# Macaron block on one Trainium2 core: where two splits, the second layer norm's transposes and three waits stand in the attention loop

## What was changed

Five places are edited. ScalarE's two splits of sequence b+2 (for b of 1 to 5) go from slots 6 and 8 to slots 8 and 10; in slot 10 the second stands before `oT_copy` and `ln2`. For b of 1 to 6 the second layer norm's transposes go directly behind `max_T`, and `xT_copy` goes between the two transfers of the maxima. For b = 0 the second of these transfers goes one slot later on ScalarE, and VectorE's `combine(0, 3)` goes behind `max_low`. The load of the rows for that combine goes ahead of 13 bias rows in the DMA queue. For b = 7, `zero_scatter(1)` goes behind the layer norm's `rstd_of` on GpSimd, and a wait ahead of it goes.

```diff
@@ SyncE (DMA queue)
                 if b == 0:
                     sp.dma_start(grow, pairs(0, 2)).then_inc(g_landed, 16)
+                if b + 3 < B:
+                    sp.wait_ge(comb[0], 4 * (b + 1))
+                    sp.dma_start(grow, pairs(0, b + 3)).then_inc(g_landed, 16)
+                if b == 0:
                     sp.wait_ge(rows_landed[1], 16 * 13)
                     for j in range(13):
                         bias_row(2, j)
-                if b + 3 < B:
-                    sp.wait_ge(comb[0], 4 * (b + 1))
-                    sp.dma_start(grow, pairs(0, b + 3)).then_inc(g_landed, 16)
@@ GpSimd
                 if b == B - 1:
                     pool.wait_ge(s2_full, 16 * b + 7)
                     scatter2(b - 2, [2 * b - 3])
-                    pool.wait_ge(s2_full, 16 * b + 12)
-                    zero_scatter(1)
...
                     rstd_of(2, b - 1, 2 * b - 2, TB)
+                if b == B - 1:
+                    zero_scatter(1)
@@ ScalarE
                     attention_exp(b, s)
+                    if s == 12 and b == 0:
+                        max_row(1, 1)
...
-                    if s == (6 if b else 11) and b + 2 < B:
+                    if s == (8 if b else 11) and b + 2 < B:
                         part(b + 2, 0)
                     if s == 7 and b >= 1:
                         aT_copy(b - 1)
-                    if s == (8 if b else 12) and b + 2 < B:
+                    if s == (10 if b else 12) and b + 2 < B:
                         part(b + 2, 1)
...
                     if s == (max_slot(b) if b else 11) and b + 1 < B:
                         max_high(b + 1)
                         max_row(b + 1, 0)
-                        max_row(b + 1, 1)
-                    if s == 13 and b >= 1:
+                        if b:
+                            xT_copy(2, b - 1, xT, psD[:, 0:N])
+                            max_row(b + 1, 1)
+                    if s == 13 and b == B - 1:
                         xT_copy(2, b - 1, xT, psD[:, 0:N])
@@ VectorE
-                    if s == (9 if b else 11) and b + 3 < B:
+                    if s == 9 and b >= 1 and b + 3 < B:
                         combine(0, b + 3)
...
                     if s == 12 and b == 0:
+                        combine(0, b + 3)
                         normalize(b, 0)
@@ TensorE
-                    if s == 13 and b >= 1:
+                    if s == (max_slot(b) if b + 1 < B else 13) and b >= 1:
                         pe.wait_ge(att_done, 4 * b + 2)
                         ln_T(2, b - 1, lambda t: xn2[:, (b - 1) % 2, t, 0:D], psD)
```

## The computation

```python
def ffn(x):
    scores = softmax(xt @ router_w, axis=-1)
    expert_weights, expert_idx = top_k(scores, 2)
    h = gelu(einsum('td,edf->tef', xt, w1)) * einsum('td,edf->tef', xt, v1)
    y = einsum('tef,efd->ted', h, w2)
    return sum(expert_weights * take_along(y, expert_idx)) + bias

def attn(x):
    q, k = rotary(q), rotary(k)
    attn = einsum('bhqd,bhkd->bhqk', q, k) * SCALE + alibi
    w = softmax(attn, axis=-1)
    return einsum('bhqk,bhkd->bhqd', w, v) @ proj_w.T + proj_b

x = x + 0.5 * ffn(layernorm(x))
x = x + attn(layernorm(x))
x = x + 0.5 * ffn(layernorm(x))
```

## The kernel as it stood

| | |
|---|---|
| time, median of three runs | 481.85 us (478.38 to 483.63) |
| the profiled execution: own time, span | 485.28 us, 483.5 us |
| TensorE, VectorE, ScalarE, GpSimd busy | 86%, 63%, 49%, 50% |
| mean granted TensorE clock | 0.951 |
| span from 236 to 260 us (sequence 3 for the most part) | TensorE 20.34 us busy of 24.00, VectorE 17.45, ScalarE 13.56, GpSimd 11.06 |
| `xT_copy` of the second layer norm (L801), in sequence 3 | 0.38 us |
| transfers of the maxima (L930) to landing, median | 2.3 us |

### Profiler output for the unedited kernel

One profiled execution on the slowest core, in us unless ns is written; L12 is line 12 of the kernel. 1 busy time (PEld: TensorE's weight loads), 2 busy tenths in 40 slices (PEclk: granted clock), 3 DMA queues, 4 the chain that ended last, 5 costly groups with the idle time before them and its releaser, 6 DMA issues.

```text
span 483.5 us, 11942 instructions
## 1 busy us (share of the span) xinstructions
PE 416.9 (86%) x3959; PEld 354.1 (73%) x3959; DVE 302.6 (63%) x909; ACT 234.6 (49%) x568; POOL 242.4 (50%) x342
## 2 busy tenths in 40 slices
PE   1999997999999787889797989889768999999880
PEld 0888886989999664667575667667538999989880
DVE  3777978356676582776677586756515675444662
ACT  3744452444534555453656555556534444545331
POOL 7677788555643232332726253524421767774341
PEclk9999998899999997998999899999967999999897
DMA  8981120334442233020303011210021222325322
GB/s 222 301 117 56 50 88 19 86 73 112 94 103 65 59 70 90 17 72 14 99 15 87 26 51 41 61 31 15 23 83 34 71 77 75 105 74 149 98 74 79
DMA packets 52640, 37.21 MB, mean 77 GB/s; under 512 B 5890, under 2 KB 49634, under 8 KB 52450
## 3 DMA queue, kind: packets, MB, share of 16 engines
q1 hardware_dynamic: 47142, 25.52, 21.9%
q0 software_dynamic: 4784, 10.54, 6.5%
q10 hardware_dynamic: 656, 0.40, 0.4%
HBM read 14.98 MB, written 12.96 MB: 58 GB/s over the span
## 4 chain that ended last, share of the span: by engine, by line
PE 31%; issue 12%; POOL 10%; DVE 8%; ACT 6%; DMA 5%; SPq 3%; ACTq 2%; POOLq 0%; DVEq 0%
POOL yp L554 6%; PE bank L1717 5%; PE bank L1571 4%; DVE nm L1333 3%; PE bank L1674 3%; PE bank L1683 3%; PE bank L1704 3%; ACT stage L937 3%; PE bank L1553 2%; PE bank L1564 2%; PE bank L1555 2%; PE bank L1554 2%; ACTq L930 2%; DMA yp<-scr,dest 2%; DVE scr L1325 1%
## 5 line engine op out<-in xcount | busy, mean ns | idle before, releaser
L554 POOL DMA_INDIRECT yp<-scr,dest x77 | 75.0, 974 | 90.9 <-ACT scr L830 80.9
L1333 DVE TENSOR_REDUCE nm<-bank 128x2 f32<-128x512 f32 x128 | 83.7, 684 | 31.4 <-PE bank L1683 30.8
L937 ACT ACTIVATE stage<-bank 128x512 f32<-128x512 f32 x128 | 73.5, 596 | 55.6 <-PE bank L1683 52.1
L1209 DVE TENSOR_TENSOR scr<-bank,scr 128x352 f32<-128x352 f32 x77 | 43.0, 559 | 49.3 <-ACT scr L843 48.1
L1683 PE MATMUL bank<-near_slopes,near_ints 96*128 96x64 bf16 x1024 | 73.5, 194 | 0.0
L1683 PEld LDWEIGHTS bank<-near_slopes,near_ints 96*128 96x128 bf16 x1024 | 66.6, 99 | 7.4
L1571 PE MATMUL bank<-wd,scr 128*128 (+1 forms) x462 | 65.5, 279 | 1.3 <-ACT scr L823 1.3
L1553 PE MATMUL bank<-wu,xbT 128*128 x154 | 58.4, 379 | 5.8 <-DVE scr L1209 3.2
L823 ACT ACTIVATE scr<-bank 96x128 f32<-96x128 f32 x77 | 21.1, 273 | 84.0 <-DVE scr L1192 82.6
L1571 PEld LDWEIGHTS bank<-wd,scr 128*128 128x128 f32 (+1 forms) x462 | 58.8, 195 | 1.8 <-issue 1.7
L1674 PE MATMUL bank<-qk_rows 126*128 126x256 bf16 x256 | 49.4, 278 | 6.6 <-DVE nm L1333 4.9
(11 more groups left out here) (225 smaller groups left out, 802.5 us busy)
## 6 DMA issues: line engine op xcount, KB each, us to landing
qk_rows<-lev SPq DMA_DIRECT2D x96, 64.0 KB
scr<-xs SPq DMA_DIRECT2D x77, 64.5 KB
stage<-yp SPq DMA_DIRECT2D x8, 256.0 KB, 4.1
scr<-yp SPq DMA_DIRECT2D x6, 256.0 KB, 3.2
stage<-in_w SPq DMA_DIRECT2D x8, 176.0 KB, 4.0
stage<-in_v SPq DMA_DIRECT2D x8, 176.0 KB, 5.4
xs<-qk_rows SPq DMA_DIRECT2D x3, 451.5 KB, 11.1
yp<-scr,dest POOLq DMA_INDIRECT x77
```

The source lines that it names most:

```text
L554: nc.gpsimd.indirect_dma_start(out=yp[PHASE[n]][:, :], out_offset=bass.IndirectOffsetOnAxis(ap=dest[:, n:n + 1], axis=0), in_=ysb[:, n % Y ...
L937: nc.scalar.activation(probs[:, g % RING, kt, 2 * (hp % 2):2 * (hp % 2) + 2, :], psS2[(b * 16 + j) % 3][:, :].rearrange("p (h n) -> p h n" ...
L1333: nc.vector.tensor_reduce(nm[:, qt, 2 * hp:2 * hp + 2], psS1[i % 2][:, :].rearrange("p (h n) -> p h n", h=2), AX.X, ALU.max, negate=True). ...
```

## On the chip

The kernel now needs 1.1% more time.

The changed kernel takes 487.96 us in the median (485.01 to 490.42) against 482.52 us before: ratio 1.0114, 95% interval 1.0073 to 1.0156, about 5.5 us slower. The prediction was 495 us with a range from 486 to 502 us. The profiled execution has a span of 487.6 us at a mean granted clock of 0.942 (before: 483.5 us at 0.951).

What follows compares the result with a forecast made beforehand. Each attention sequence was taken to end on the maxima's chain, transposed, copied and sent, while TensorE idles. The terms, 14 + 0.4 - 1.5 - 0.5 = +12.4 us, plus 1 us for the clock, gave 495 us, range 486 to 502.

Steps and rivals of the forecast that it cites:

- The gain of the later split: First split in slot 8: the projection behind it no longer starts late, 1.00 us in each of five sequences.
- The stall: ScalarE idle before the second layer norm: maxima's copy and both transfers 2.4 us later in each of sequences 1 to 5.
- The copy between the two transfers: The 0.38 us copy between the maxima's transfers adds 0.4 us in each of sequences 1 to 6.
- Sequence 0: Most of a 2.9 us stall of ScalarE goes; 1.5 us gained, since the next layer norm ends the stretch.
- the end of attention: Last sequence: layer norm's 3.8 us wait goes, but second feed-forward loads still wait for zeros; about 0.5 us gained.
- A lower clock behind idle stretches: Idle stretches may lower TensorE's clock a little, costing another 1 us.
- The two small gains: Gains of 1.5 us in sequence 0 and about 0.5 us in the last sequence.
- The strongest counter-case: Slot 10's stall absorbed by slack of the exponentials, only gains count: 472 us; faster by over 1% given 0.10.

## Looking back

### Why the kernel became slower, by less than half of what was predicted

The main cause of the measured outcome (482.5 to 488.0 us, ratio 1.0114) is that ScalarE's second split of q and k was moved from slot 8 to slot 10, in front of the second layer norm. GpSimd's program makes that norm's rstd only behind its last split step, which needs this split. The norm started 3.13 us after that step's start, and ScalarE stood idle for 2.7 us in each of five sequences. With the splits put back and the rest of the change kept the kernel took 478.85 us (0.9923), with the splits moved alone in the old kernel 490.36 us (1.0182), and with the splits where the change has them but rstd ahead of the last split step 472.30 us (0.9799). The move of the splits costs about 9 us net; taking the stall out of it gave about 15 us.

The Trainium skill says the same of the order: in "PSUM — Partial Sum Buffer", section "Engine vs sequencer instructions", the queues of ScalarE, VectorE and GpSimdE are strictly first in, first out. Here the trace agrees for GpSimd: its last split step started 0.08 us after the split's end, and the rstd behind it started at 262.69 us although its statistics were ready at 259.0 us.

Point by point:

- The gain of the later split was said to be 1.00 us in each of five sequences, the projection's wait. The runs agree with it: in the changed kernel that wait fell from 5.6 us in six to 0.6 us in one, and the kernel with rstd ahead, which keeps the gain and has no stall, is 0.9923 - 0.9799 = 0.0124 of 482.5 us faster than the one with the splits put back, 6.0 us or 1.2 us in a sequence. The two differ in the place of rstd too, so the gain is not measured quite alone.
- The stall was said to move the transfers of the maxima by 2.4 us in each of five sequences after that gain, 12 us. The mechanism was right and the stall's length too: 2.7 us of idle time, and `ln2` 3.13 us after the step against 3.14 us predicted. The term of the sum came out smaller: 9.2 us as part of the whole change (6.5 to 11.9), 8.8 us alone (5.4 to 12.2). So 12 us is at the edge of what was measured. It was not an even 2.4 us either: in one pair of profiles sequences 1 to 5 grew by 1.0, 0.5, 3.0, 3.6 and 3.3 us against the kernel with the splits put back, the large ones where the granted clock was 0.79 to 0.88. Why the first two lost so little was not isolated.
- The copy between the two transfers was said to hold the second back by its 0.38 us, in six sequences, 2.4 us in all. This step failed. The second transfer was issued 0.60 us behind the first instead of 0.56 us (263.37 and 263.93 us in the kernel before, 266.68 and 267.28 after): ScalarE issued the transfer while it ran the copy. With this reordering alone the kernel took 479.92 us (0.9973, interval 0.9941 to 1.0005), 1.3 us less than before if anything. The wait of the router logits for that copy, 6.1 us in six waits before, was 0.5 us there. I had put it aside because the transfer ends last, and it mostly does: TensorE's wait for the transfers rose from 1.9 us in three to 7.2 us in six, so that only a little was gained.
- Sequence 0 was taken as 1.5 us gained, because the next layer norm would end the stretch. In the changed kernel's profile the stall of 2.87 us is gone, and that norm waits 1.13 us for GpSimd. Alone the edits of sequence 0 gave 2.4 us (0.9951, interval 0.9904 to 0.9998), and 1.5 us lies in the interval.
- For the end of attention I took 0.5 us, since the second feed-forward's loads wait for the zeros. The zero scatter moved alone gave 1.3 us (0.9974, interval 0.9946 to 1.0002). The reason was right: the stall of 3.8 us on ScalarE and TensorE turned into one of 3.8 us for the blocks' rows.
- A lower clock behind idle stretches was given 1 us. In the profile of the changed kernel the sequences 3 to 5 have a granted clock of 0.79, 0.86 and 0.88. In their slow stretches a pair of score matmuls takes 0.61 instead of 0.38 us and 16 matmuls of the weighted values 1.90 instead of 1.05 us: the level of 1.2 GHz instead of 2.4 GHz. Set against the kernel with rstd ahead, the stall cost 2.8 us in the interval at full clock in both and 3.9 us on average in these three. Over all the runs the median granted clock was 0.946 with the change, 0.944 with the splits moved alone, 0.960 for the kernel before (0.957 on a second chip) and 0.970 with rstd ahead: the kernels with the stall have the lowest. But the kernel before has slow stretches too (0.83 from 183 to 213 us, 0.85 from 334.6 to 362 us). What the clock adds to the timed difference is inside the splits' 9 us and was not separated.

In numbers: predicted 12 for the splits, 2.4 for the copy, -1.5, -0.5 and +1 for the clock, 13.4 us, which from 481.85 us gives 495 us. Measured one by one: about +9 (the clock's part in it), -1.3, -2.4 and -1.3 us, which sum to 4; the whole change measured 5.5. The forecast was 7.9 us above the measured change, and two terms carry most of that. The copy was put 3.7 us too high: it was to cost 2.4 us and cost nothing. The splits and the clock together were put about 4 us too high, 13 against 9, which lies just above the upper ends of 11.9 and 12.2 us. The two small gains were put 1.7 us too low, both within their intervals. One by one these make 9.4 us; the 1.5 us that are left over are within the noise. The strongest counter-case, that slack of the exponentials absorbs the stall and the time is 472 us, did not come; 472 us came only when the stall was taken out.

### What to carry to other kernels

When a step moves later on one engine, follow the in-order programs of the engines that wait for it, and look for what stands behind the waiting instruction there: it is held up as well. Here the waiting split step could come late without harm, and the rstd behind it, which needed nothing from it, could not. The cure was to move the independent work ahead of the waiting step, which turned 488 into 472 us without touching the splits. A stall that is removed just ahead of another wait is worth little by itself: look for what the next consumer waits for, as the zero scatter did here.

### What the runs showed of the hardware

- An activation queued between two transfers issued by ScalarE did not delay the second: a copy of 0.38 us started at 267.25 us, the second issue at 267.28 us. The first issue had lasted 0.53 us, from 266.68 us, and without a copy between them the issues of the kernel before stood 0.56 us apart. The first issue did hold up the copy: ScalarE's datapath stood idle for 0.60 us before it, though its input had been there since 266.1 us.
- Attention has stretches in which TensorE runs at the 1.2 GHz level (16 matmuls of the weighted values take 1.90 instead of 1.05 us), and they lie in other places in each kernel (mean granted clock before: 0.83 from 183 to 213 us, in sequences 0 and 1; after: 0.79 from 236.70 to 266.28 us, in sequences 2 and 3). One interval of a profile can differ by over 2 us with it. From the copy of the maxima in sequence 0 to that in sequence 1 the kernel before took 32.87 us at 0.84; the kernel with only the zero scatter moved, whose program is the same up to the last sequence, took 30.56 us at 0.94. The expectation that I had drawn from one profile, that attention ends 6 to 7 us earlier without the stall at its end and the kernel takes 477 to 479 us, was too large; timed, that edit gave 1.3 us.
